# Count blocks copied out in rounds of four cells that run across the steps

**Profile.** One profiled execution on the slowest core, in us unless ns is written; L12 is line 12 of the kernel. 1 busy time (PEld: TensorE's weight loads), 2 busy tenths in 40 slices (PEclk: granted clock), 3 DMA queues, 4 the chain that ended last, 5 costly groups with the idle time before them and its releaser, 6 DMA issues.

```text
span 6357.0 us, 120600 instructions
## 1 busy us (share of the span) xinstructions
PE 3710.3 (58%) x46035; PEld 3058.9 (48%) x46035; DVE 4031.2 (63%) x7214; ACT 2398.1 (38%) x5124; POOL 4008.9 (63%) x4023
## 2 busy tenths in 40 slices
PE   8255555555555555435555555655555556898885
PEld 7244444333233333224555545555454445887775
DVE  5444444455555555635667667667676777888999
ACT  2111111111111111113444444444444445788885
POOL 3766666666666666676565666566666665336996
PEclk7555555555555555555565666566666667999998
DMA  4555412121212111113333333333333334687775
GB/s 163 176 164 169 127 47 51 47 57 47 49 49 49 49 48 48 43 34 57 60 62 64 62 65 63 62 66 63 63 68 63 61 67 79 193 229 198 212 212 141
DMA packets 1135498, 576.24 MB, mean 91 GB/s; under 512 B 752611, under 2 KB 1074543, under 8 KB 1134785
## 3 DMA queue, kind: packets, MB, share of 16 engines
q1 hardware_dynamic: 1030017, 457.40, 29.9%
q0 software_dynamic: 104896, 110.96, 7.2%
HBM read 399.84 MB, written 168.16 MB: 89 GB/s over the span
## 4 chain that ended last, share of the span: by engine, by line
PE 21%; another core or an unknown queue 20%; issue 20%; DVE 14%; POOL 10%; ACT 9%; SPq 4%; DMA 1%; DVEq 0%; ACTq 0%; POOLq 0%
PE ps L1388 5%; PE ps L1616 4%; ACT rb L1772 3%; DVE ps L2309 2%; POOL meta_b L1184 2%; POOL meta_b L1181 2%; SPq L866 2%; PE ps L1427 2%; PE ps L1348 2%; ACT rb L1817 2%; ACT at_table L1817 1%; PE ps L1376 1%; DVE row_src L2440 1%; POOL by_src L1058 1%
## 5 line engine op out<-in xcount | busy, mean ns | idle before, releaser
L1058 POOL DMA_INDIRECT by_src<-meta_a,row_src x1612 | 1626.3, 1009 | 1008.1 <-issue 473.0
L1046 POOL DMA_INDIRECT ring<-h_table,meta_b x1616 | 1646.7, 1019 | 881.3 <-issue 449.4
L1683 ACT ACTIVATE ring<-ring,meta_b 128x48 f32<-128x48 f32 x1616 | 386.3, 322 | 2108.4 <-DMA ring<-h_table,meta_b 2084.6
L1388 PE MATMUL ps<-ring,WX 128*128 128x48 bf16 x2188 | 437.9, 235 | 560.5 <-DVE row_src L2440 326.6
L1427 PE MATMUL ps<-meta_a,w1T 104*112 104x256 f32 x806 | 424.2, 624 | 494.2 <-DMA meta_a<-in_attrT 228.6
L2804 DVE TENSOR_TENSOR meta_b<-big,ps 128x1152 bf16<-128x1152 bf16 (+1 forms) x546 | 698.9, 1280 | 0.0
L1570 PE MATMUL ps<-dst_i,meta_b 128*128 128x128 bf16 x2450 | 355.7, 284 | 537.1 <-ACT rb L1817 242.6
L1388 PEld LDWEIGHTS ps<-ring,WX 128*128 128x128 bf16 x2188 | 361.4, 165 | 573.3 <-DVE row_src L2440 336.3
L1388 PE MATMUL ps<-row_src,WX 128*128 128x48 bf16 x4376 | 493.7, 233 | 234.2 <-issue 233.4
L1522 PE MATMUL ps<-WX,meta_b 128*128 128x49 bf16 (+1 forms) x14742 | 572.7, 197 | 54.0 <-issue 38.9
L1522 PEld LDWEIGHTS ps<-WX,meta_b 128*128 128x128 fp8e4 (+1 forms) x14742 | 553.4, 106 | 60.9 <-issue 55.3
(11 more groups left out here) (388 smaller groups left out, 8854.6 us busy)
## 6 DMA issues: line engine op xcount, KB each, us to landing
by_src<-default SPq DMA_DIRECT2D x44, 1456.0 KB
meta_a<-by_src SPq DMA_DIRECT2D x229, 234.0 KB, 3.8
rb<-lo_rows SPq DMA_DIRECT2D x202, 256.0 KB
rb<-src_rows SPq DMA_DIRECT2D x273, 144.0 KB
rb<-dst_rows SPq DMA_DIRECT2D x273, 144.0 KB
meta_a<-in_attrT SPq DMA_DIRECT2D x402, 80.0 KB
ring<-h_table,meta_b POOLq DMA_INDIRECT x1616
by_src<-meta_a,row_src POOLq DMA_INDIRECT x1612
```

The source lines that it names most:

```text
L1046: pool.indirect_dma_start(ring[:, gg % RING, j, 0:width], None, table, bass.IndirectOffsetOnAxis(ap=index(g * GROUP + j), axis=0)) \
L1058: pool.indirect_dma_start(by_src, bass.IndirectOffsetOnAxis(ap=row_src[:, t:t + 1], axis=0), rec[:, q % RECS, j, :], None).then_inc(s_sc[q ...
L1388: mm = pe.matmul(acc_of(FROM[T] + h, FEAT), hot_w[:, g % 2, h, :, j], rows, start=False, stop=False, skip_group_check=True)
L1683: scaled = act.activation(row, row, ACT.Copy, scale=meta_b[:, t, M_NORM:M_NORM + 1])
```

**Old kernel.**

| | us |
|---|---|
| median of 3 runs (lowest, highest) | 6355.49 (6351.12, 6364.66) |
| profiled execution, its own time | 6358.86 |
| its span in the profile | 6357.0 |
| busy: TensorE matmul / weight load | 3710.3 / 3058.9 |
| busy: VectorE / ScalarE / GpSimd | 4031.2 / 2398.1 / 4008.9 |
| copies of count blocks (L1817), first and last start | 2927.8, 5419.9 |

**Task.**

```python
x = _layernorm(x + _L0_gnn_ref(x, edge_weight1, ..., src, dst, edge_type_8))      # per relation, summed by dst
x = _layernorm(x + _L1_gnn_ref(x, edge_weight1, src, dst))                        # softmax over the edges of a dst
x = _layernorm(x + _L2_gnn_ref(src, dst, x))                                      # two steps, degree-normed, below
x = _layernorm(x + _L3_gnn_ref(x, edge_index, edge_attr_40, edge_weight, ...))    # gated messages, summed by src

def _L2_gnn_ref(row, col, x):                  # N_LAYERS = 2
    r, c = concatenate([row, loop]), concatenate([col, loop])
    deg = segment_sum(ones, r); dinv = rsqrt(deg); w = dinv[r] * dinv[c]
    for _ in range(N_LAYERS):
        x = segment_sum(w[:, None] * x[c], r)
    return x

gate = silu(edge_attr @ W1.T + b1) @ W2.T + b2   # in _L3_gnn_ref, needs nothing of the layers before
```

**Change tried.** Rounds have four cells in place of three, fill the 512 columns of a bank, and are counted over all cells in one run: a round may begin in one step and end in the next. ScalarE copies a round at the step in which it ends, in one instruction, or in two where the round passes from one slot to another that doesn't lie behind it in the same tensor. The store of a step waits until the round with its last cell has been copied. `build_K` waits for `s_nr` in place of `s_blk`.

```diff
--- before
+++ after
@@ -71,6 +71,7 @@
 CELLS = N_BUCKETS * PER_SRC
 SG = 9
 TRIO = 3
+QUART = 4
 SGROUPS = -(-CELLS // SG)
 CTILES = SGROUPS * SG
 RTILES = -(-(CTILES + 1) // GROUP) * GROUP
@@ -304,6 +305,8 @@
         blk_slots = [at_table[:, 8 * PER_SRC + i * SG * P // 4:8 * PER_SRC + (i + 1) * SG * P // 4].bitcast(U8) for i in range(3)] \
             + [rb[:, :, :].rearrange("p s n -> p (s n)").bitcast(U8)[:, i * SG * P:(i + 1) * SG * P] for i in range(3, 6)]
         STORES = len(blk_slots)
+        blk_areas = [at_table[:, 8 * PER_SRC:8 * PER_SRC + 3 * SG * P // 4].bitcast(U8),
+                     rb[:, :, :].rearrange("p s n -> p (s n)").bitcast(U8)[:, 3 * SG * P:6 * SG * P]]
         assert 8 * PER_SRC + 3 * SG * P // 4 <= TILES and SG * P <= TILES_IN
 
         red = sb("red", [P, 2, QUAD, SPAN])
@@ -499,11 +502,19 @@
             return s_oha, m + 1
 
 
-        ROUNDS = -(-CELLS // TRIO)
+        ROUNDS = -(-CELLS // QUART)
+
+        def counted_by(a):
+
+            return ROUNDS if a == SGROUPS - 1 else (a + 1) * SG // QUART
+
+        def rounds_of(a):
+
+            return range(counted_by(a - 1) if a else 0, counted_by(a)) if 0 <= a < SGROUPS else range(0)
 
         def count_bank(r):
 
-            first = REDUCED * SG // TRIO
+            first = -(-REDUCED * SG // QUART)
             return (5, 1)[r % 2] if r < first else 5 if (r - first) % 2 else 4
 
         def pieces(a):
@@ -890,7 +901,7 @@
 
             def blocks_store(a):
 
-                sp.wait_ge(s_blke, BLKE + min(3 * a + 3, ROUNDS))
+                sp.wait_ge(s_blke, BLKE + -(-min(a * SG + SG, CELLS) // QUART))
                 for d, j0, j1, at in pieces(a):
                     sp.dma_start(blocks[d * P:(d + 1) * P, j0 * P:j1 * P], blk_slots[a % STORES][:, at * P:(at + j1 - j0) * P]) \
                         .then_inc(s_blkw[a % STORES], 16)
@@ -1552,38 +1563,43 @@
                                        start=(T % PER_SRC == 0), stop=(T % PER_SRC == PER_SRC - 1))
                     mm.then_inc(s_nr, 1)
 
-                def count_cells(r):
-
-                    if not 0 <= r < ROUNDS:
+                def count_cells(a, j0, j1):
+
+                    if not 0 <= a < SGROUPS:
                         return
-                    a, u = divmod(r, SG // TRIO)
-                    pe.wait_ge(s_ohs, a + 1)
-                    pe.wait_ge(s_blke, BLKE + r - 1)
-                    if r == REDUCED * SG // TRIO:
-                        pe.wait_ge(s_rec, QUADS_IN)
-                        pe.matmul(bank(6, SLOTS), zeros_b[:, 0:P], zeros_b[:, 0:SLOTS], start=True, stop=False,
-                                  skip_group_check=True)
-                    for i in range(min(TRIO, CELLS - r * TRIO)):
+                    for j in range(j0, j1):
+                        T = a * SG + j
+                        if T >= CELLS:
+                            continue
+                        r = T // QUART
+                        if j == 0:
+                            pe.wait_ge(s_ohs, a + 1)
+                        if T % QUART == 0:
+                            pe.wait_ge(s_blke, BLKE + r - 1)
+                        if T == REDUCED * SG:
+                            pe.wait_ge(s_rec, QUADS_IN)
+                            pe.matmul(bank(6, SLOTS), zeros_b[:, 0:P], zeros_b[:, 0:SLOTS], start=True, stop=False,
+                                      skip_group_check=True)
                         if a >= REDUCED:
-                            pe.matmul(bank(6, 1, at=cell_dst(r * TRIO + i)), ohK_n[:, a % 2, u * TRIO + i, :], XP1[:, 0, 0, FEAT:EW],
+                            pe.matmul(bank(6, 1, at=cell_dst(T)), ohK_n[:, a % 2, j, :], XP1[:, 0, 0, FEAT:EW],
                                       start=False, stop=False, skip_group_check=True)
-                        mm = pe.matmul(bank(count_bank(r), P, at=i * P), ohS_n[:, a % 3, :, u * TRIO + i], ohK_n[:, a % 2, u * TRIO + i, :],
+                        mm = pe.matmul(bank(count_bank(r), P, at=T % QUART * P), ohS_n[:, a % 3, :, j], ohK_n[:, a % 2, j, :],
                                        start=True, stop=True)
-                    mm.then_inc(s_blk, 1)
+                        if T % QUART == QUART - 1 or T == CELLS - 1:
+                            mm.then_inc(s_blk, 1)
 
                 hidden(0, s_attr)
                 for q in range(PLACES):
                     for n in steps_at(q):
                         if n < SGROUPS:
                             attend_take(n)
-                        count_cells(3 * (n - 3))
-                        count_cells(3 * (n - 3) + 1)
+                        count_cells(n - 3, 0, 6)
                     if q + 1 < QUADS_IN:
                         hidden(q + 1, s_attr)
                     if q < QUADS_IN:
                         gate(q)
                     for n in steps_at(q):
-                        count_cells(3 * (n - 3) + 2)
+                        count_cells(n - 3, 6, SG)
                         if 0 <= n - 3 < SGROUPS:
                             attend_give(n - 3)
                 pe.wait_ge(s_rec, QUADS_IN)
@@ -1807,29 +1823,38 @@
 
                 def blocks_out(r):
 
-                    if not 0 <= r < ROUNDS:
-                        return
-                    a, u = divmod(r, SG // TRIO)
-                    w = min(TRIO, CELLS - r * TRIO) * P
+                    t0, t1 = r * QUART, min(r * QUART + QUART, CELLS)
+                    a0, a1 = t0 // SG, (t1 - 1) // SG
                     act.wait_ge(s_blk, r + 1)
-                    if u == 0 and a >= STORES:
-                        act.wait_ge(s_blkw[a % STORES], stored(a - STORES))
-                    act.activation(blk_slots[a % STORES][:, u * TRIO * P:u * TRIO * P + w], bank(count_bank(r), w), ACT.Copy).then_inc(s_blke, 1)
+                    for a in range(a0, a1 + 1):
+                        if a * SG >= t0 and a >= STORES:
+                            act.wait_ge(s_blkw[a % STORES], stored(a - STORES))
+                    cuts = [t0, a1 * SG, t1] if a1 > a0 and a1 % 3 == 0 else [t0, t1]
+                    for u0, u1 in zip(cuts, cuts[1:]):
+                        slot = u0 // SG % STORES
+                        at = (slot % 3 * SG + u0 % SG) * P
+                        ins = act.activation(blk_areas[slot // 3][:, at:at + (u1 - u0) * P],
+                                             bank(count_bank(r), (u1 - u0) * P, at=(u0 - t0) * P), ACT.Copy)
+                    ins.then_inc(s_blke, 1)
 
                 def attend_step(n):
 
                     for m in range(2) if n == 0 else []:
                         distance(m)
                         turn(m)
-                    blocks_out(3 * (n - 3))
+                    rs = rounds_of(n - 3)
+                    for r in rs[0:1]:
+                        blocks_out(r)
                     if n + 2 < REDUCED:
                         distance(n + 2)
-                    blocks_out(3 * (n - 3) + 1)
+                    for r in rs[1:-1]:
+                        blocks_out(r)
                     if n + 2 < REDUCED:
                         turn(n + 2)
                     elif n + 2 < SGROUPS:
                         turn_at_once(n + 2)
-                    blocks_out(3 * (n - 3) + 2)
+                    for r in rs[1:][-1:]:
+                        blocks_out(r)
 
                 act.activation(small[:, 1, 0:1], zeros_c[:, 0:1], ACT.Silu)
                 for q in range(PLACES):
@@ -2808,7 +2833,7 @@
                 def build_K(a):
 
                     if a >= 2:
-                        dve.wait_ge(s_blk, 3 * (a - 1))
+                        dve.wait_ge(s_nr, a - 1)
                     for d, j0, j1, at in pieces(a):
                         full = [P, j1 - j0, P]
                         dve.tensor_tensor(ohK_n[:, a % 2, at:at + j1 - j0, :],
```

**Effect.** New time over old: 1.0418, so slower.

The kernel became slower: 6616.46 us median (6606.32 to 6633.10) against 6352.86 us for the kernel before, a ratio of 1.0418 (95% interval 1.0405 to 1.0432), or 264 us. The profiled execution's span is 6582.5 us, against 6357.0 before. The counting of blocks, from the first to the last start of its matmul, took 2492.3 us before (2927.2 to 5419.5) and 2732.9 us after (2914.6 to 5647.5). This stretch grew by 240.6 us and the whole span by 225.5: the loss lies there.

A forecast was written before the change was run, and what follows sets the result against it. No engine was full; a ring of waits set the time: TensorE counts, ScalarE copies, the store follows, then SyncE's next attribute load. An extra 173 us less 60 us gave 113 us more: 6470 us, range 6300 to 6640 us.

The forecast's parts named there:

- The cause: In SyncE's queue, a step's store waits for a copy finished in the next step and delays the attribute load behind it.
- it waits 3.4 us: TensorE on odd steps: a copy of 0.65 us and a load of 3.6 us, less 0.9 us of six count matmuls.
- an extra of 173 us: TensorE's wait for attributes: an extra 1.7 us on each of 102 odd steps, beyond the 228.6 us before.
- The forecast saving of some 60 us: TensorE's 537 us wait ahead of count matmuls shrinks only some 60 us, as third rounds still need this step's first copy.
- About the same ScalarE time: ScalarE's 817 copies, 398 us, become 613 of at most 0.65 us plus roughly 70 second pieces, together about the same time.
- The way to a faster kernel: Queue's delay falls into TensorE's existing gaps and some 130 us of its copy waits go, ending near 6230 us; faster 0.25.

**Why the prediction had the direction and not the size.**

The forecast was 6470 us, slower by 113 us; the kernel took 6616.46 us, slower by 264 us, inside the range of 6300 to 6640 us near its end.

**The cause was right.** The main cause of the loss is the order of SyncE's queue: a store that waits for a copy of the next step stands ahead of the attribute load that TensorE needs next. TensorE's wait for attributes rose from 228.6 to 610.4 us. The changed kernel with nothing altered but attribute loads issued one place earlier, ahead of the store, took 1.0035 of the time before instead of 1.0418; with nothing altered but stores one step later, 1.0012. And the kernel before, its rounds of three kept, with stores that wait for one round more, took 1.0586. Earlier loads help the kernel before as well (0.9915), so, like against like, the queue's order is about 3.0 points of the 4.2 (1.0418 less the 1.2% by which the two kernels with earlier loads differ).

**The failing step: "it waits 3.4 us", an extra of 173 us.** The forecast let TensorE wait 3.4 us for attributes, 1.7 us more than before, in each of 102 steps whose store holds an attribute load back. This term was mis-sized: the wait for attributes rose by 381.8 us. In the program's order each `hidden` matmul of the trace can be put to its place. Attribute loads end before the steps do, so 118 stores have such a load at the very next place, and the change holds 86 of them back for a copy of the next step, those of steps 0, 1 and 2 modulo four:

```
step of the store, mod 4              0       1       2       3 (not held back)
times                                 28      29      29      32
TensorE's wait before, us             39.9    51.2    48.7    62.8
TensorE's wait after, us              160.4   225.1   84.5    54.6
```

All 86 waited, 5.5 us each and not 3.4: 470.0 us in place of 139.8, an extra of 330.2 us. Behind the stores that are not held back nothing was added (54.6 us against 62.8); the rest of the rise, 59.9 us, came at other places, 41.8 of it at 37 where a store that is held back stands one place earlier.

The sum had counted the copy (0.65 us), the store and the load (3.6 us), less six count matmuls that TensorE still has to do (0.9 us), as if ScalarE began the copy while TensorE did them. It does not. Over the 57 steps of the first two columns, on average, the copy began 2.8 us behind the sixth matmul's end in the profile, took 0.6 us, and 3.3 us went from its end to `hidden`: together the 6.8 us that TensorE waited. In 14 of them it began before that end, as forecast; in the others 1 to 15 us behind it. So the copy and the load had about the forecast's size, and the copy's start was wrong. ScalarE stood idle in these 2.8 us; in 41 of the 57 steps the release that it waited for is one that the profile can't name. In the third column TensorE had already stood for the same copy ahead of its third round of counting, so less of the wait is left at `hidden`, 2.9 us each.

That ScalarE waits like this stood in the rows of the copies in the kernel before: 460.8 us for a release that the profile can't name at the copies into one tensor, and as much again at those into the other,

```profile
L1817 ACT ACTIVATE rb<-ps 128x384 uint8<-128x384 f32 x405 | 195.7, 486 | 573.4 <-remote 508.1
```

together 3.5 us for the three copies of each of the 273 steps. As long as the queue's next load did not hang on a step's first copy, little of it was in TensorE's way; the change put it into the chain.

**The forecast saving of some 60 us in TensorE's waits for copies was wrong in kind.** In the changed kernel the idle time at the count matmuls fell by 31.3 us, from 537.1 to 505.8, while TensorE stood longer at `hidden`. With the attribute loads issued earlier, so that it no longer stood there, rounds of four had 796.4 us of it and rounds of three 664.9. A third round still waits for this step's first copy, as the prediction said, but in every fourth step it now begins before the gate matmuls and not behind them. Cutting the counting at the third round's start, besides the earlier loads, gave 0.9927 in place of 1.0035 (on another chip, so compared by these ratios), which is that of rounds of three with the same loads (0.9915) within the intervals. That kernel also keeps the changed wait in `build_K`, which so has no cost that shows, though no run put it back alone. So rounds of four, freed of both faults, are worth nothing that these runs can show.

**"About the same ScalarE time" was right:** 372.2 against 394.9 us. Copies of 512 columns took 0.60 us in the median, second pieces were 68. ScalarE still stood idle for 1242 us right ahead of these copies, so 23 us less of work bought nothing that shows.

**The way to a faster kernel did not come.** It needed the queue's delay to fall into gaps in which TensorE waits anyway. TensorE's waits for ScalarE at `hidden` did fall, from 177.2 to 111.1 us, so some of the delay was hidden; far less than was added.

**What to carry to other kernels.**

When a transfer comes to depend on a later event, look at what stands behind it in the same queue. Here the late store itself was not urgent: what cost was the load that the queue issued behind its wait, and in the kernel before one store wait that ends a copy later was enough to cost 5.9%. Move the urgent load ahead of it or the transfer further back. When rounds no longer coincide with steps, place the border of each round against the other work in the program's order, and when a new dependence goes through an engine, add the idle time that the engine shows ahead of that operation, not only the operation's own length.

**What the runs showed of the hardware.**

TensorE's signals can come microseconds after the end that the profile gives for the matmul. What the page calls "remote" ahead of the copies is this: the semaphore that ScalarE waited on is incremented by the count matmul, and in the trace's semaphore records the increment stands at 4006.94 us where the matmul's end stands at 4004.01. In the kernel before, five increments of TensorE, for matmuls with ends from 4002.70 to 4005.74 us, all stand between 4009.55 and 4009.76, and VectorE and ScalarE both go on at 4009.6. The timeline before, 4000 to 4022 us:

```profile
4002.53 0.82 PE L1570 MATMUL ps<-dst_i,meta_b 128*128 128x128 bf16 x6
...
4005.23 0.51 PE L1440 MATMUL ps<-w2T,meta_a 113*128 113x96 f32 x1 [0.37 <-issue]
...
4009.58 0.62 DVE L2844 TENSOR_TENSOR meta_b<-ps,big 128x441 f32<-128x441 f32 x1 [4.89 <-remote]
4009.63 0.49 ACT L1817 ACTIVATE at_table<-ps 128x384 uint8<-128x384 f32 x1 [8.14 <-remote]
```

The Trainium skill, page "Perfetto Trace Analysis", section "Tensor Engine Instruction (MATMUL, LD_WEIGHTS)", states that the end in a profile is an estimate and that the semaphore's update is pushed later, when PSUM has acknowledged the writes. The trace agrees that the two differ, in these six cases by 2.9 to 6.9 us; what held the updates back, and whether the matmuls themselves ran later than their records say, no run here shows. So the cause of the 2.8 us by which the copies began late stays open.
